# Two places in place of three for the hidden tiles between gelu and the second product, with the low-part products last

## The chip, the cores and the metric

The kernel runs on 1 core of one Trainium2 chip. The metric is the device time of one execution in microseconds (us); lower is better. Engines are named as the profile names them: PE is TensorE, PEld its weight loads, DVE is VectorE, ACT is ScalarE, POOL is GpSimd, SP is SyncE, which here issues only transfers.

## The reference

Four layers follow one another. Each normalises x in 4 channel groups, applies an expert-wise pair of matrix products with a gelu between them, and adds the result to x. Layers 0 and 3 have biases and the tanh gelu, layers 1 and 2 have no biases and the exact gelu.

```python
x = x + _L0_conv_ref(_gn(x), w1, b1, w2, b2)   # x: (2, 8, 512, 256) float32
x = x + _L1_conv_ref(_gn(x), wi, wo)
x = x + _L2_conv_ref(_gn(x), wi, wo)
x = x + _L3_conv_ref(_gn(x), w1, b1, w2, b2)
...
# inside a layer, for each of 8 experts: 2 x 512 tokens, D = 256, F = 1024
h = jax.nn.gelu(jnp.einsum('ebnd,edf->ebnf', xe, w1) + b1)
out = jnp.einsum('ebnf,efd->ebnd', h, w2) + b2
```

## The kernel before

The order is written by hand: each engine has its own program, and semaphores tie them together. There are 32 **groups** g (4 layers x 8 experts). A group has two slabs j of 512 tokens and eight chunks k of 128 hidden columns, so 16 **tiles** n; in most groups they alternate between the slabs (`TILES`). In group 0 all of slab 0 comes first; in the last group slab 0 comes first, and slab 1 follows as two halves of 256 tokens.

To keep fp32 accuracy each operand is held as a high and a low fp32r part, and a product is made of three: high x high, high weight x low, low weight x high. PE's work on a tile is `hidden(n)`: 6 products (two halves c of D, three each) into `hid_ps[:, n % LAG]`, one PSUM bank; and `second(n)`: 6 products from `h_hi` and `h_lo` into `out_ps[:, j, c]`, which collects over the 8 chunks of a slab. `LAG` is both the number of places for hidden tiles (in `hid_ps`, `h_hi` and `h_lo`) and the distance on PE: in step n of its loop PE issues `second(n - LAG)` and then `hidden(n)`. With LAG = 3 four blocks of 6 products stand between `hidden(n)` and `second(n)`.

Between the two, ACT (`gelu`) makes `h_hi` from the bank (L476) and then writes the full-precision gelu back into the bank (L477); DVE (`low_hidden`, L590) subtracts the two and writes `h_lo`. `second(n)` waits for `h_ready`, which `low_hidden(n)` raises.

DVE does other work in fixed places between two `low_hidden`. At each **turn** from one group to the next it empties the sums of the group before:

```python
for n in range(len(TILES)):
    ...
    low_hidden(n)
    ...
    if g > 0:
        if g - 1 > 0 and i == 0:
            evict(g - 1, 0)
        if i == 1:
            evict(g - 1, 1)
```

Here i is the tile's number in its group. `evict` is two adds of a 128x512 bank into x (`add_out`, L603 with a bias, L605 without), and its last one raises `acc_free[j]`. The first `second` of a group that writes slab j's banks again waits for it. In tiles 2 and 3 DVE then takes the finished slabs' statistics (L527, L529) or, in the last layer, turns them for the store (L627). In groups 0 to 2 it also reads x in: statistics (L527), transposes (L546), copies (L552), and the small chain `x_deviations` (L561 to L572) and `x_variances` (L581 to L585), which waits for small products of PE (`spread_means` L414, `spread_vars` L423) that stand at fixed n in PE's loop.

Of the kernel before, what the change touches and what calls it, by code (L numbers as in the profile page):

```python
# [18 lines left out]
C = D // P  # L19
K = F // P  # L20
# [2 lines left out]
Q = P // B  # L23
W = D // Q
HALF = K // 2
LAG = 3
LAYERS = 4
G = E * LAYERS
LAST = G - 1
# [4 lines left out]
GELUS = [ACT.Gelu_apprx_tanh, ACT.Gelu, ACT.Gelu, ACT.Gelu_apprx_tanh]  # L34
# [29 lines left out]
def conv_layers(nc, x, w1s, b1s, w2s, b2s, out):  # L64
# [7 lines left out]
    with ctx:  # L72
        def sb(name, shape, dt=F32):
            return ctx.enter_context(nc.sbuf_tensor(name, shape, dt))

        def pb(name, shape):
            return ctx.enter_context(nc.psum_tensor(name, shape, F32))

        def sem(name):
            return ctx.enter_context(nc.semaphore(name))  # L80
# [7 lines left out]
        w2_hi = sb("w2_hi", [P, K, C, P], F32R)  # L88
        w2_lo = sb("w2_lo", [P, K, C, P], F32R)
        xn_hi = sb("xn_hi", [P, 2, J, C * N], F32R)  # L90
        xn_lo = sb("xn_lo", [P, 2, J, C * N], F32R)
        h_hi = sb("h_hi", [P, LAG, N], F32R)
        h_lo = sb("h_lo", [P, LAG, N], F32R)
        x_cur = sb("x_cur", [P, C * N])
# [24 lines left out]

        hid_ps = pb("hid_ps", [P, LAG, N])  # L120
        out_ps = pb("out_ps", [P, J, C, N])
# [25 lines left out]
        xn_first = sem("xn_first")  # L147
        xn_ready = sem("xn_ready")
        hid_done = sem("hid_done")
        gelu_done = sem("gelu_done")  # L150
        h_ready = sem("h_ready")
        out_done = sem("out_done")
# [213 lines left out]
        @block.tensor  # L366
        def _(pe):
            def hidden(n):
                g, j, k, part = TILES[n]
                t0, t1 = TOKENS[part]  # L370
                if k == 0 and n > 0:
                    pe.wait_ge(xn_ready, J * g + j)
                if k % HALF == 0 and j == 0:
                    pe.wait_ge(w1_ready, 2 * g + k // HALF + 1)
                cols = slice(k * P, (k + 1) * P)
                o = hid_ps[:, n % LAG, 0:t1 - t0]
                for c in range(C):
                    if n == 0:
                        pe.wait_ge(xn_first, c + 1)
                    toks = slice(c * N + t0, c * N + t1)  # L380
                    hi, lo = xn_hi[:, g % 2, j, toks], xn_lo[:, g % 2, j, toks]
                    nc.tensor.matmul(o, w1_hi[:, c, cols], hi, start=(c == 0), stop=False)  # L382
                    nc.tensor.matmul(o, w1_hi[:, c, cols], lo, start=False, stop=False)  # L383
                    mm = nc.tensor.matmul(o, w1_lo[:, c, cols], hi, start=False, stop=(c == C - 1))  # L384
                mm.then_inc(hid_done, 1)

            def second(n):
                g, j, k, part = TILES[n]
                t0, t1 = TOKENS[part]
                if k % HALF == 0 and j == 0:  # L390
                    pe.wait_ge(w2_ready, 2 * g + k // HALF + 1)

                banks = 0 if part == 2 else j
                if k == 0 and g > 0:
                    pe.wait_ge(acc_free[banks], g + (1 if part == 2 else 0))
                pe.wait_ge(h_ready, n + 1)
                hi, lo = h_hi[:, n % LAG, 0:t1 - t0], h_lo[:, n % LAG, 0:t1 - t0]
                for c in range(C):
                    o = out_ps[:, banks, c, 0:t1 - t0]
                    nc.tensor.matmul(o, w2_hi[:, k, c, :], hi, start=(k == 0), stop=False)  # L400
                    nc.tensor.matmul(o, w2_hi[:, k, c, :], lo, start=False, stop=False)  # L401
                    mm = nc.tensor.matmul(o, w2_lo[:, k, c, :], hi, start=False, stop=(k == K - 1))  # L402
                    if k == K - 1:
                        mm.then_inc(out_done, 1)
                if k == HALF - 1 and j == J - 1:
                    mm.then_inc(w2_used, 1)

            def spread_means(job):
                h0, h1, s0, s1 = X_JOBS[job]
                n = (h1 - h0) * (s1 - s0)  # L410
                at = 256 + 32 * job
                pe.wait_ge(x_stats, X_JOB_STATS[job])
                o = small_ps[:, at:at + n].rearrange("p (h s) -> p h s", h=h1 - h0)
                nc.tensor.matmul(o, spread[:, :], x_mv[:, h0:h1, s0:s1, 0], start=True,  # L414
                                 stop=True).then_inc(means_spread, 1)

            def spread_vars(job):
                h0, h1, s0, s1 = X_JOBS[job]
                n = (h1 - h0) * (s1 - s0)
                at = 256 + 32 * job + 16  # L420
                pe.wait_ge(devs_made, job + 1)
                o = small_ps[:, at:at + n].rearrange("p (h s) -> p h s", h=h1 - h0)
                nc.tensor.matmul(o, spread[:, :], x_dev[:, h0:h1, s0:s1], start=True,  # L423
                                 stop=True).then_inc(vars_spread, 1)

            pe.wait_ge(spread_set, 1)
            pe.wait_ge(ident_set, 2)
            for _ in range(2 * WARM_UP):
                nc.tensor.matmul(small_ps[:, 0:P], ident, ident, start=True, stop=True)
            for i in range(2):  # L430
                if i == 0:
                    pe.wait_ge(x_stats, 1)
                else:
                    pe.wait_ge(x_stats, 2)
                mm = nc.tensor.matmul(small_ps[:, 256:257], spread[:, :], x_mv[:, 0, i, 0:1], start=(i == 0),
                                      stop=(i == 1))
            mm.then_inc(means_spread, 1)
            pe.wait_ge(devs_made, 1)
            for i in range(2):
                mm = nc.tensor.matmul(small_ps[:, 272:273], spread[:, :], x_dev[:, 0, i:i + 1], start=(i == 0),  # L440
                                      stop=(i == 1))
            mm.then_inc(vars_spread, 1)
            pe.wait_ge(bias_loaded, 16 * 4)
            n1, n2 = 2 * E * K, 2 * E
            nc.tensor.transpose(bias_ps[:, 0:n1], b1_rows, ident)
            for c in range(C):
                tr = nc.tensor.transpose(bias_ps[:, n1 + c * n2:n1 + (c + 1) * n2], b2_rows[:, c:D:C],
                                         ident[0:n2, 0:n2])
            tr.then_inc(bias_turned, 1)
            for _ in range(WARM_UP):  # L450
                nc.tensor.matmul(hid_ps[:, 0, 0:P], ident, ident, start=True, stop=True)

            for n in range(len(TILES) + LAG):
                if n >= LAG:
                    second(n - LAG)
                if n in (3, PER + 3, 3 * PER + 3):
                    spread_vars({3: 1, PER + 3: 2}.get(n, 3))
                if n < len(TILES):
                    hidden(n)
                if n in (2, 14, 3 * PER - 2):  # L460
                    spread_means({2: 1, 14: 2}.get(n, 3))
# [3 lines left out]
        def _(act):  # L465
            def gelu(n):
                g, j, k, part = TILES[n]
                t0, t1 = TOKENS[part]
                layer, e = divmod(g, E)
                bias = 0.0  # L470
                if layer in BIASED:
                    at = (BIASED[layer] * E + e) * K + k
                    bias = b1_cols[:, at:at + 1]
                o = hid_ps[:, n % LAG, 0:t1 - t0]
                act.wait_ge(hid_done, n + 1)
                nc.scalar.activation(h_hi[:, n % LAG, 0:t1 - t0], o, GELUS[layer], bias=bias)  # L476
                nc.scalar.activation(o, o, GELUS[layer], bias=bias).then_inc(gelu_done, 1)  # L477

            def round_half(g, h, half_of, loaded, rounded):
# [272 lines left out]
```

## Time and profile before

| | |
|---|---|
| median of 3 runs | 1421.62 us (1421.21 to 1421.64) |
| the profiled execution's own time | 1423.76 us |
| its span, first to last instruction | 1421.9 us |
| PE busy | 1411.2 us, 99% of the span |
| DVE busy | 588.6 us, 41% |
| ACT busy | 732.8 us, 52% |
| POOL busy | 629.9 us, 44% |
| mean granted clock of PE | 0.997 of full speed |

The span is read from the profiled execution, whose own time is 2.1 us above the median. An engine's busy share is a mean over the whole span; what an engine waits for is read from the views of single stretches.

### The profile page before, as it was taken

The numbers are of one execution on the slowest core, as the hardware profiler recorded it, in microseconds if no ns is written. First come the engines' busy times: TensorE is split into PE (matmuls) and PEld (weight loads), VectorE is DVE, ScalarE is ACT, GpSimd is POOL, SyncE is SP. The second block draws the span as 40 slices with busy tenths as digits, with TensorE's granted clock in tenths as the row PEclk, the third lists the DMA queues.
The fourth block names the chain that finished last, engine by engine and source line by source line (L and its number), as shares of the span: only waits on it lengthen the run. The fifth ranks groups of instructions, "written<-read, shape, count | busy, mean of one in ns | idle before, by whom it ended". The sixth has DMA issues, their size and how long they took to land.

```text
span 1421.9 us, 16186 instructions
## 1 busy us (share of the span) xinstructions
PE 1411.2 (99%) x6329; PEld 1173.0 (82%) x6329; DVE 588.6 (41%) x956; ACT 732.8 (52%) x1172; POOL 629.9 (44%) x401
## 2 busy tenths in 40 slices
PE   8999999999999999999999999999999999999998
PEld 7888888888888888888888888888888888888888
DVE  5766543344443344432444423444334444234443
ACT  3555555555554454554544544545545555555554
POOL 4455443443724554254542545425543473354420
PEclk9999999999999999999999999999999999999999
DMA  9551111102111021111112112111120331232311
GB/s 216 106 126 45 45 60 35 56 30 59 60 58 31 30 74 45 59 31 58 47 43 60 51 39 60 44 46 59 30 59 30 89 89 42 77 89 66 84 30 30
DMA packets 119117, 85.03 MB, mean 60 GB/s; under 512 B 69744, under 2 KB 102656, under 8 KB 119040
## 3 DMA queue, kind: packets, MB, share of 16 engines
q1 hardware_dynamic: 118304, 83.77, 21.7%
q8 instruction: 50, 0.82, 0.2%
q10 hardware_dynamic: 736, 0.21, 0.1%
q14 instruction: 27, 0.22, 0.1%
HBM read 75.58 MB, written 8.39 MB: 59 GB/s over the span
## 4 chain that ended last, share of the span: by engine, by line
PE 98%; DMA 0%; SPq 0%; DVE 0%; POOL 0%; issue 0%; ACT 0%; DVEq 0%; POOLq 0%
PE hid_ps L382 16%; PE hid_ps L383 16%; PE hid_ps L384 16%; PE out_ps L400 16%; PE out_ps L402 16%; PE out_ps L401 16%; DMA w_raw<-w 0%; SPq L196 0%; POOL w_lo L269 0%; ACT w_hi L482 0%; DVE blocks L627 0%; DVE xn_lo L667 0%; POOL rstd L326 0%; DVE resid L663 0%; DVE resid L603 0%
## 5 line engine op out<-in xcount | busy, mean ns | idle before, releaser
L590 DVE TENSOR_TENSOR h_lo<-hid_ps,h_hi 128x512 fp32r<-128x512 f32 (+1 forms) x520 | 355.1, 683 | 802.9 <-ACT hid_ps L477 802.6
L269 POOL TENSOR_TENSOR w_lo<-w_raw,w_hi 128x1024 fp32r<-128x1024 f32 x128 | 310.0, 2426 | 536.8 <-ACT w_hi L482 533.2
L382 PE MATMUL hid_ps<-xn_hi,w_hi 128*128 128x512 f32 (+1 forms) x1040 | 402.9, 387 | 2.5 <-DVE xn_lo L667 2.4
L383 PE MATMUL hid_ps<-xn_lo,w_hi 128*128 128x512 f32 (+1 forms) x1040 | 402.4, 387 | 0.0
L384 PE MATMUL hid_ps<-xn_hi,w_lo 128*128 128x512 f32 (+1 forms) x1040 | 402.2, 387 | 0.0
L400 PE MATMUL out_ps<-h_hi,w_hi 128*128 128x512 f32 (+1 forms) x1040 | 401.6, 386 | 0.0
L401 PE MATMUL out_ps<-h_lo,w_hi 128*128 128x512 f32 (+1 forms) x1040 | 401.2, 386 | 0.0
L402 PE MATMUL out_ps<-h_hi,w_lo 128*128 128x512 f32 (+1 forms) x1040 | 401.2, 386 | 0.0
L476 ACT ACTIVATE h_hi<-hid_ps,b_cols 128x512 fp32r<-128x512 f32 (+1 forms) x264 | 178.8, 677 | 319.7 <-PE hid_ps L384 319.7
L476 ACT ACTIVATE h_hi<-hid_ps 128x512 fp32r<-128x512 f32 x256 | 153.2, 599 | 351.8 <-PE hid_ps L384 351.8
L382 PEld LDWEIGHTS hid_ps<-xn_hi,w_hi 128*128 128x128 f32 x1040 | 196.0, 188 | 42.8 <-issue 2.6
L384 PEld LDWEIGHTS hid_ps<-xn_hi,w_lo 128*128 128x128 f32 x1040 | 196.0, 188 | 39.6
L383 PEld LDWEIGHTS hid_ps<-xn_lo,w_hi 128*128 128x128 f32 x1040 | 196.0, 188 | 39.3
L402 PEld LDWEIGHTS out_ps<-h_hi,w_lo 128*128 128x128 f32 x1040 | 195.4, 188 | 39.2
L401 PEld LDWEIGHTS out_ps<-h_lo,w_hi 128*128 128x128 f32 x1040 | 195.4, 188 | 39.2
L400 PEld LDWEIGHTS out_ps<-h_hi,w_hi 128*128 128x128 f32 x1040 | 195.3, 188 | 39.3
L477 ACT ACTIVATE hid_ps<-hid_ps,b_cols 128x512 f32<-128x512 f32 (+1 forms) x264 | 169.1, 640 | 0.0
L283 POOL TENSOR_TENSOR xn_lo<-x_cur,xn_hi 128x1024 fp32r<-128x1024 f32 x63 | 151.8, 2409 | 9.6 <-issue 0.4
L477 ACT ACTIVATE hid_ps<-hid_ps 128x512 f32<-128x512 f32 x256 | 151.9, 593 | 0.0
L482 ACT ACTIVATE w_hi<-w_raw 128x1024 fp32r<-128x1024 f32 x128 | 140.0, 1094 | 8.3 <-DMA w_raw<-w 8.3
L276 POOL TENSOR_SCALAR x_cur<-resid,neg_mean,rstd 128x1024 f32<-128x1024 f32 x56 | 67.4, 1204 | 11.4 <-issue 10.7
L527 DVE BATCH_NORM_STATS2 bn<-resid 128x6 f32<-128x512 f32 x108 | 69.5, 686 | 5.3 <-issue 0.4
(69 smaller groups left out, 307.1 us busy)
## 6 DMA issues: line engine op xcount, KB each, us to landing
w_raw<-w SPq DMA_DIRECT2D x128, 512.0 KB, 4.0
out<-blocks SPq DMA_DIRECT2D x60, 128.0 KB, 2.5
blocks<-x SPq DMA_DIRECT2D x32, 128.0 KB, 3.5
resid<-x SPq DMA_DIRECT2D x24, 128.0 KB, 4.6
x<-x SPq DMA_DIRECT2D x8, 128.0 KB, 4.7
out<-blocks SPq DMA_DIRECT2D x6, 64.0 KB, 2.1
out<-blocks ACTq DMA_DIRECT2D x2, 64.0 KB, 2.2
resid<-b ACTq DMA_DIRECT2D x2, 32.0 KB
```

The costliest lines, as they stand in the source:

```text
L269: nc.gpsimd.tensor_tensor(lo, raw, hi.bitcast(F32), ALU.subtract).then_inc(ready, 1)
L283: nc.gpsimd.tensor_tensor(xn_lo[:, g % 2, j, :], x_cur[:, :], xn_hi[:, g % 2, j, :].bitcast(F32), ALU.subtract).then_inc(xn_ready, 1)
L382: nc.tensor.matmul(o, w1_hi[:, c, cols], hi, start=(c == 0), stop=False)
L383: nc.tensor.matmul(o, w1_hi[:, c, cols], lo, start=False, stop=False)
L384: mm = nc.tensor.matmul(o, w1_lo[:, c, cols], hi, start=False, stop=(c == C - 1))
L400: nc.tensor.matmul(o, w2_hi[:, k, c, :], hi, start=(k == 0), stop=False)
L401: nc.tensor.matmul(o, w2_hi[:, k, c, :], lo, start=False, stop=False)
L402: mm = nc.tensor.matmul(o, w2_lo[:, k, c, :], hi, start=False, stop=(k == K - 1))
L476: nc.scalar.activation(h_hi[:, n % LAG, 0:t1 - t0], o, GELUS[layer], bias=bias)
L477: nc.scalar.activation(o, o, GELUS[layer], bias=bias).then_inc(gelu_done, 1)
L482: nc.scalar.activation(hi, raw, ACT.Copy).then_inc(rounded, 1)
L590: nc.vector.tensor_tensor(h_lo[:, n % LAG, 0:t1 - t0], hid_ps[:, n % LAG, 0:t1 - t0], h_hi[:, n % LAG, 0:t1 - t0].bitcast(F32), ALU.subtra ...
```

## The change

`LAG` becomes 2, so there are two places for hidden tiles, and PE issues `second(n)` one step earlier, with two blocks of 6 products between `hidden(n)` and `second(n)`. The first gelu instruction (now L481) raises a new semaphore, `high_done`. `second(n)` is written in two parts: the four products that need only `h_hi` come first and wait for `high_done`; the two that read `h_lo` come last and wait for `h_ready`.

```diff
-LAG = 3
+LAG = 2
...
+        high_done = sem("high_done")
...
-                pe.wait_ge(h_ready, n + 1)
+
+                pe.wait_ge(high_done, n + 1)
                 hi, lo = h_hi[:, n % LAG, 0:t1 - t0], h_lo[:, n % LAG, 0:t1 - t0]
                 for c in range(C):
                     o = out_ps[:, banks, c, 0:t1 - t0]
                     nc.tensor.matmul(o, w2_hi[:, k, c, :], hi, start=(k == 0), stop=False)
-                    nc.tensor.matmul(o, w2_hi[:, k, c, :], lo, start=False, stop=False)
-                    mm = nc.tensor.matmul(o, w2_lo[:, k, c, :], hi, start=False, stop=(k == K - 1))
+                    nc.tensor.matmul(o, w2_lo[:, k, c, :], hi, start=False, stop=False)
+                pe.wait_ge(h_ready, n + 1)
+                for c in range(C):
+                    o = out_ps[:, banks, c, 0:t1 - t0]
+                    mm = nc.tensor.matmul(o, w2_hi[:, k, c, :], lo, start=False, stop=(k == K - 1))
                     if k == K - 1:
                         mm.then_inc(out_done, 1)
...
-                nc.scalar.activation(h_hi[:, n % LAG, 0:t1 - t0], o, GELUS[layer], bias=bias)
+                nc.scalar.activation(h_hi[:, n % LAG, 0:t1 - t0], o, GELUS[layer],
+                                     bias=bias).then_inc(high_done, 1)
```

The order of ACT, DVE and POOL stays as it was. PE's order moves. Its rows at the turn into a group of layer 1, before, from the last product of that group's third `hidden` to the end of its first `second`:

```order
L384 MATMUL hid_ps<-xn_hi,w1_lo 128x512
L400 MATMUL out_ps<-h_hi,w2_hi 128x512 [waits h_ready,acc_free0,w2_ready]
L401 MATMUL out_ps<-h_lo,w2_hi 128x512
L402 MATMUL out_ps<-h_hi,w2_lo 128x512
L400 MATMUL out_ps<-h_hi,w2_hi 128x512
L401 MATMUL out_ps<-h_lo,w2_hi 128x512
L402 MATMUL out_ps<-h_hi,w2_lo 128x512
```

The same `second` now, behind the last product of the group's second `hidden`:

```order
L385 MATMUL hid_ps<-xn_hi,w1_lo 128x512
L402 MATMUL out_ps<-h_hi,w2_hi 128x512 [waits high_done,acc_free0,w2_ready]
L403 MATMUL out_ps<-h_hi,w2_lo 128x512
L402 MATMUL out_ps<-h_hi,w2_hi 128x512
L403 MATMUL out_ps<-h_hi,w2_lo 128x512
L407 MATMUL out_ps<-h_lo,w2_hi 128x512 [waits h_ready]
L407 MATMUL out_ps<-h_lo,w2_hi 128x512
```

So the wait for `acc_free0` stands 12 products earlier behind the group's first `hidden` than it did (12 in place of 24), and the wait for the low part stands four products after the wait for the high part.

At the program's start PE's rows before run from the last product of `hidden(2)` over `spread_means` (L414) and `second(0)` to `spread_vars` (L423):

```order
L384 MATMUL hid_ps<-xn_hi,w1_lo 128x512
L414 MATMUL small_ps<-x_mv,spread 128x2 [waits x_stats]
L400 MATMUL out_ps<-h_hi,w2_hi 128x512 [waits h_ready,w2_ready]
L401 MATMUL out_ps<-h_lo,w2_hi 128x512
L402 MATMUL out_ps<-h_hi,w2_lo 128x512
L400 MATMUL out_ps<-h_hi,w2_hi 128x512
L401 MATMUL out_ps<-h_lo,w2_hi 128x512
L402 MATMUL out_ps<-h_hi,w2_lo 128x512
L423 MATMUL small_ps<-x_dev,spread 128x2 [waits devs_made]
```

Now `second(0)` stands ahead of `hidden(2)`, and between the two small products stands `second(1)`:

```order
L385 MATMUL hid_ps<-xn_hi,w1_lo 128x512
L419 MATMUL small_ps<-x_mv,spread 128x2 [waits x_stats]
L402 MATMUL out_ps<-h_hi,w2_hi 128x512 [waits high_done]
L403 MATMUL out_ps<-h_hi,w2_lo 128x512
L402 MATMUL out_ps<-h_hi,w2_hi 128x512
L403 MATMUL out_ps<-h_hi,w2_lo 128x512
L407 MATMUL out_ps<-h_lo,w2_hi 128x512 [waits h_ready]
L407 MATMUL out_ps<-h_lo,w2_hi 128x512
L428 MATMUL small_ps<-x_dev,spread 128x2 [waits devs_made]
```

So `spread_means` comes 6 products later in PE's program than before, and the `second` behind it reads tile 1, whose `low_hidden` stands on DVE behind the chain that waits for `spread_means`.

## Rows read from the trace of the kernel before

**Rows 1.** The page: busy time by engine, and the chain that ended last, by engine.
```profile
PE 1411.2 (99%) x6329; PEld 1173.0 (82%) x6329; DVE 588.6 (41%) x956; ACT 732.8 (52%) x1172; POOL 629.9 (44%) x401
...
PE 98%; DMA 0%; SPq 0%; DVE 0%; POOL 0%; issue 0%; ACT 0%; DVEq 0%; POOLq 0%
```

**Rows 2.** Waits: engine, line, waited for: us in total, times, longest.
```profile
PE hid_ps L382 <- DVE xn_lo L667: 2.4, 1, 2.4
```

**Rows 3.** Timeline, PE at the turn into group 9: start us, length us, instruction.
```profile
413.19 0.39 PE L400 MATMUL out_ps<-h_hi,w_hi 128*128 128x512 f32 x1
...
413.87 0.39 PE L400 MATMUL out_ps<-h_hi,w_hi 128*128 128x512 f32 x1
...
418.63 0.39 PE L400 MATMUL out_ps<-h_hi,w_hi 128*128 128x512 f32 x1
```

**Rows 4.** Timeline, ACT and DVE at the turn into group 9 (no bias).
```profile
413.39 0.60 ACT L476 ACTIVATE h_hi<-hid_ps 128x512 fp32r<-128x512 f32 x1 [1.63 <-PE hid_ps L384]
...
414.51 0.69 DVE L590 TENSOR_TENSOR h_lo<-hid_ps,h_hi 128x512 fp32r<-128x512 f32 x1 [2.03 <-ACT hid_ps L477]
415.12 1.28 DVE L605 TENSOR_TENSOR resid<-out_ps,resid 128x512 f32<-128x512 f32 x2
```

**Rows 5.** Timeline, PE and DVE at the turn into group 2 (biased).
```profile
108.07 0.39 PE L400 MATMUL out_ps<-h_hi,w_hi 128*128 128x512 f32 x1
...
109.54 0.69 DVE L590 TENSOR_TENSOR h_lo<-hid_ps,h_hi 128x512 fp32r<-128x512 f32 x1 [2.03 <-ACT hid_ps L477]
110.15 1.40 DVE L603 SCALAR_TENSOR_TENSOR resid<-out_ps,b_cols,resid 128x512 f32<-128x512 f32 x2
```

**Rows 6.** Timeline, DVE, PEld and PE where a weight load waits or follows a small product.
```profile
11.30 0.45 DVE L649 TENSOR_SCALAR x_dev<-x_dev,x_mv 128x1 f32<-128x1 f32 x2
...
11.81 0.52 PEld L440 LDWEIGHTS small_ps<-x_dev,spread 128*128 128x128 f32 x4 [1.01 <-DVE x_dev L649]
...
25.57 0.19 PEld L400 LDWEIGHTS out_ps<-h_hi,w_hi 128*128 128x128 f32 x1
...
25.91 0.39 PE L401 MATMUL out_ps<-h_lo,w_hi 128*128 128x512 f32 x1
```

**Rows 7.** Timeline, POOL and PE at the turn into group 25.
```profile
1104.50 4.80 POOL L269 TENSOR_TENSOR w_lo<-w_raw,w_hi 128x1024 fp32r<-128x1024 f32 x2
...
1109.51 0.39 PE L400 MATMUL out_ps<-h_hi,w_hi 128*128 128x512 f32 x1
```

**Rows 8.** Timeline, PE and DVE at the program's start.
```profile
23.65 0.63 PE L382 MATMUL hid_ps<-xn_hi,w_hi 128*128 128x512 f32 x1
25.45 0.28 PE L414 MATMUL small_ps<-x_mv,spread 128*128 128x2 f32 x2
...
25.77 0.16 DVE L561 COPY x_var<-small_ps 128x1 f32<-128x1 f32 x1 [2.30 <-PE small_ps L414]
...
26.86 0.68 DVE L590 TENSOR_TENSOR h_lo<-hid_ps,h_hi 128x512 fp32r<-128x512 f32 x1
```

**Rows 9.** Timeline, PE and DVE in the last group's half tiles.
```profile
1408.90 0.28 PE L400 MATMUL out_ps<-h_hi,w_hi 128*128 128x256 f32 x1
...
1410.65 0.39 DVE L590 TENSOR_TENSOR h_lo<-hid_ps,h_hi 128x256 fp32r<-128x256 f32 x1
...
1414.66 0.28 PE L400 MATMUL out_ps<-h_hi,w_hi 128*128 128x256 f32 x1
...
1415.71 0.42 DVE L590 TENSOR_TENSOR h_lo<-hid_ps,h_hi 128x256 fp32r<-128x256 f32 x1 [1.01 <-ACT hid_ps L477]
```

**Rows 10.** Stretches: us, busy by engine, PEclk, DMA share, GB/s; and two PE waits there.
```profile
10.00:15.00 5.00, 3.57 (x28) 3.34 (x29) 2.72 (x11) 2.15 (x2) 1.89 (x1) 1.00 0.90 190
18.00:20.00 2.00, 1.97 (x4) 1.17 (x5) 1.76 (x4) 0.00 (x0) 0.33 (x1) 0.50 0.94 283
...
11.81 0.61 PE L440 MATMUL small_ps<-x_dev,spread 128*128 128x1 f32 x4 [0.92 <-DVE x_dev L649]
...
18.02 0.77 PE L382 MATMUL hid_ps<-xn_hi,w_hi 128*128 128x512 f32 x1 [2.44 <-DVE xn_lo L667]
```

## The prediction

> **What bounds the kernel now.** I read the page first: PE is busy 99% of the span, and 98% of the chain that ended last is PE [rows 1]. Then the waits: after its start PE waits for nobody but once, 2.4 us ahead of the first `hidden` [rows 2]. So the time is PE's products at their spacing, and the only question is whether the change makes PE wait. For that I read the timeline around a turn. PE issues 24 products from 413.19 to 418.63 [rows 3], so 0.2267 us each and 2.72 for 12. ACT and DVE follow each tile with a fixed delay, and both rest in between (the bracket at the end of their rows) [rows 4].
>
> I write T for the start of the first product behind `hidden(n)`. At 413.19 it stands behind tile 0 of group 9, and the `second` of that tile starts at 418.63, T + 5.44 [rows 3]. That distance is the slack that the change halves: `second(n)` is now due at T + 2.72, and its first low-part product at T + 2.72 + 4 x 0.2267 = T + 3.63.
>
> **A plain tile.** Without bias ACT starts at T + 0.20 and has `h_hi` done at T + 0.80; `low_hidden` runs from T + 1.32 to T + 2.01 [rows 4]. With bias `low_hidden` ends at T + 2.16 [rows 5]. So the high part is 1.9 us early and the low part 1.5 us early: a plain tile costs nothing, from either side, while DVE and ACT come to it in time. In the same sum the low part would be 0.56 to 0.71 us early in the old order of products too, so the new order of products is worth nothing there; it helps only where DVE is late. `high_done` is raised by an instruction that runs anyway, and both waits are met when PE reaches them. The first product of a `second` carries a wait today and starts no later behind its neighbour than others: 413.19 to 413.87 is three spacings [rows 3]. I take 0 for all this.
>
> **The turn.** The group's first `second` also waits for `acc_free`, that is, for two adds that stand on DVE behind `low_hidden` of the group's first tile. Without bias the adds run 415.12 to 416.40, so they end at T + 3.21 [rows 4]; with bias 110.15 to 111.55 against T = 108.07, T + 3.48 [rows 5]. Before, PE came at T + 5.44 and never noticed. Now it comes at T + 2.72, and is 0.49 or 0.76 us too early.
>
> A wait costs more than the lateness. A weight load that waited started 0.06 us behind the end of what it waited for (11.75 to 11.81) [rows 6]. Where no long product covers the load, the next product starts 0.34 after the load's start (25.57 to 25.91) [rows 6]. So the second product starts 0.40 behind the release, where it would have started at T + 2.72 + 0.227. Cost without bias: 3.21 + 0.40 - 2.947 = 0.66; with bias 3.48 + 0.40 - 2.947 = 0.93. The bounds for the restart: 0 (cost 0.49 and 0.76), and twice the excess (0.83 and 1.10).
>
> The page "TensorE: Matmul & The Clock Gate" of the Trainium skill (step 1 of "Step-by-step: what each phase is for") says that PE pulls weight loads ahead of products in flight. If it pulled one through an unmet wait, the restart would nearly vanish, and the turns would cost the lower bound. The trace speaks against it: the load in the row above waited itself.
>
> Behind the waiting product stand the rest of that `second` and the group's third `hidden`; ACT and DVE wait for that one only. The group's second tile is not delayed, since its `hidden` stands ahead of the wait. Its adds, which free slab 1's banks, therefore end 2.72 later than the first ones, at T + 5.93 or T + 6.20, and PE comes for them at T + 5.44 plus the first stall, by the same sum just as they are ready. So one stall per turn, not two. What follows on DVE (statistics, or transposes in the last layer) falls in a step that has grown by the stall.
>
> There are 31 turns. In group 1 only the second adds remain at the turn, with the same sum. Groups 1 to 7 and 25 to 31, all biased: 14 x 0.93 = 13.0. Groups 9 to 23, no bias: 15 x 0.66 = 9.9. Group 8 (gelu without bias, adds with) ends its adds at T + 1.93 + 1.40 = T + 3.33, cost 0.78; group 24 (the other way) at T + 2.08 + 1.28 = T + 3.36, cost 0.81. **Sum of the turns: 24.5 us**; by the bounds 19.2 to 29.8.
>
> The weights are also due 2.72 us earlier at a turn. The tightest is group 25, where POOL ends the first w2 half at 1109.30, with T = 1109.51 [rows 7]; it is due at T + 2.72. No cost.
>
> **The start.** `second(0)` takes the place that `hidden(2)` had, 23.65 to 25.45 [rows 8]; `hidden(2)` then ends at 25.45 + 6 x 0.227 = 26.81, and `spread_means` comes 1.36 later. DVE started its chain 0.32 behind that product's start (25.45 to 25.77), and `low_hidden(1)` 1.09 later [rows 8]. So `low_hidden(1)` runs 28.22 to 28.90. PE loses about 0.23 to the small products (25.45 to 25.91, less one spacing) [rows 6, 8] and has `second(1)`'s four high products behind it at 27.95. Cost: 28.90 + 0.40 - 27.95 - 0.227 = 1.1. DVE's other work on x in group 0 may make one or two more low parts late; I allow 0.4, between 0 and one more wait of 1.1.
>
> **The end.** Half tiles have products 0.12 us apart (12 from 1408.90 take 1.44), so the low part is due at T + 16 x 0.12 = T + 1.92. In the tile at 1408.90 the work of `finish_part` holds `low_hidden` until 1411.04, T + 2.14 [rows 9]. With a restart 0.107 shorter for half the columns (0.29), the cost is 2.14 + 0.29 - 1.92 - 0.12 = 0.4. In the last tile no `hidden` stands between, the low part is due at T + 10 x 0.12 = T + 1.20 and ends at 1416.13, T + 1.47 [rows 9]: 0.4 again. I allow 0.2 for the tile behind the last group's transposes. Together 1.0.
>
> **The sum.** 24.5 + 1.1 + 0.4 + 1.0 = 27.0 us. Nothing is saved: the chain outside PE (the start, the final adds and stores) is untouched, and PE has as many products as before. The profiled execution has 1423.8 us around a span of 1421.9; with 27.0 more it would be 1450.8. Its own time lies 2.1 above the median 1421.62, so the runs should give **1448.6 us**, slower by 1.9%.
>
> **The rivals.**
> *Two stalls per turn.* If the second adds come later than the first by more than 2.72 us, or the restart is longer at the second wait, PE waits for slab 1's banks as well. For it speaks that both sides meet with no slack; against it that the adds of both slabs are 2.72 apart in every turn I read. At 0.3 to 0.7 us for each of 31 turns it adds 9 to 22: 1458 to 1470. Chance 0.10.
> *The clock falls at each turn.* Behind the 2.44 us wait at the start the products ran at a granted clock of 0.50, that is 1.2 GHz in place of 2.4 [rows 10]. The 12 products from 18.02 to 23.65 took 5.63 us in place of 2.72, 2.9 us lost [rows 8, 10]. At 31 turns that would be 90 us on top of the forecast: 1539. Against it: a wait of 0.92 us at 10.9 left the clock at 1.00 [rows 10], and that is as long as the stalls here. The same page of the skill ("A second HAM failure mode: psum-queue depth-cycling") tells of a kernel whose PE paused briefly and often between groups of products, and whose clock swung for it. Here the pauses are 43 us apart. Chance 0.03.
> *Not slower.* PE's spacing, 0.227 in every row of the steady part, would have to fall with the new order of `second`, where four products in a row read the same `h_hi`. All 3120 products of `second` would have to gain 27.0 / 3120 = 8.7 ns each before it decides. Against it: products that share their weights, their data or their bank with the one before have the same spacing as those that share nothing [rows 3]. Then 1422 or less. Chance 0.03, a third of it for a gain beyond 0.2%.
> *The stalls are shorter*, if PE restarts at once and the start and the end cost half: 19.2 + 1.3 = 20.5, 1442. It is the lower end of my own forecast.
>
> **How the numbers follow.** One stall per turn, 0.84 (1442 to 1455 by the bounds of the restart and the allowances); two stalls 0.10; the clock 0.03; not slower 0.03. The range 1442 to 1458 leaves out the clock, most of the second stalls and the case of no loss. A measurement of this kernel can tell about 0.2% (2.8 us) from no change; faster 0.01, within 0.02, slower 0.97.
>
> **What would show it.** In the changed profile PE's wait for `out_ps` with an add as its releaser (L609 or L611) should appear 31 times, 20 to 27 us in all, longer with bias than without; beside it two to five waits of its low-part product on `low_hidden`, under 3 us together, all at the start and the end. Between turns 16 tiles should still take 43.5 us. PEclk should stay at 9 in every slice. A wait on `h_hi` in plain tiles, 62 waits for adds, or another spacing of products would each prove a step wrong.

## The result, and the profile after

The changed kernel takes **1451.07 us** (median of 4 runs, 1450.52 to 1451.52); the kernel before, run beside it, takes 1421.41 (4 runs, 1420.87 to 1421.64). The ratio is 1.0207, with a 95% interval of 1.0195 to 1.0219: slower by 29.7 us, where 27.0 were forecast.

The page shows where it sits: PE's share of the span and of the chain that ended last fall a little [rows 1], though its busy time grows.

```profile
PE 1420.2 (98%) x6329; PEld 1169.3 (81%) x6329; DVE 589.3 (41%) x956; ACT 732.3 (51%) x1172; POOL 629.0 (43%) x401
...
PEclk9999999999999999999999999999999999999999
...
PE 95%; DVE 1%; issue 1%; DVEq 0%; DMA 0%; ACT 0%; SPq 0%; POOL 0%; POOLq 0%
```

The clock is better read from the stretch behind the start than from the 40 digits of a page, since a digit of 9 means 0.9 or more. Its column here (behind POOL's busy time) is 1.00:

```profile
20.00:1440.00 1420.00, 1400.75 (x6217) 1151.41 (x6216) 575.03 (x924) 726.19 (x1163) 623.35 (x391) 1.00 0.21 56
```

PE has as many instructions as before (6329). Its busy time grew by 9 us, because the record of a product that meets a wait is drawn longer (0.47 in place of 0.39 at 425.15 below), and that of the product ahead of it is no longer covered by the next one; the rest of the loss is idle time. The waits of PE and of its weight loads, where the steady part of before had none [rows 2]:

```profile
PEld out_ps L402 <- issue: 28.4, 30, 1.1
PE out_ps L402 <- issue: 16.6, 30, 0.7
PE out_ps L407 <- DVE h_lo L596: 1.7, 3, 0.8
PE out_ps L402 <- DVE resid L609: 0.7, 1, 0.7
```

L402 is the line of the high weights with the high part, the first product of a `second`; L407 is that of the low part. 30 + 1 waits at L402 are the 31 turns. The trace names an add as releaser at one of them only, and "issue", which means nothing that it shows, at 30. Which release it was can be read from the times. The turn into group 9, to be laid beside [rows 3, 4]:

```profile
423.77 1.28 DVE L611 TENSOR_TENSOR resid<-out_ps,resid 128x512 f32<-128x512 f32 x2
...
424.34 0.39 PE L385 MATMUL hid_ps<-xn_hi,w_lo 128*128 128x512 f32 x1
...
425.12 0.19 PEld L402 LDWEIGHTS out_ps<-h_hi,w_hi 128*128 128x128 f32 x1 [0.82 <-issue]
425.15 0.47 PE L402 MATMUL out_ps<-h_hi,w_hi 128*128 128x512 f32 x1 [0.42 <-issue]
425.46 0.40 PE L403 MATMUL out_ps<-h_hi,w_lo 128*128 128x512 f32 x1
...
426.49 1.28 DVE L611 TENSOR_TENSOR resid<-out_ps,resid 128x512 f32<-128x512 f32 x2
...
427.75 0.40 PE L385 MATMUL hid_ps<-xn_hi,w_lo 128*128 128x512 f32 x1
427.82 0.19 PEld L402 LDWEIGHTS out_ps<-h_hi,w_hi 128*128 128x128 f32 x1
427.98 0.40 PE L402 MATMUL out_ps<-h_hi,w_hi 128*128 128x512 f32 x1
...
468.56 0.39 PE L385 MATMUL hid_ps<-xn_hi,w_lo 128*128 128x512 f32 x1
```

The adds end at 423.77 + 1.28 = 425.05, and the weight load of the waiting product starts at 425.12. At the spacing of 0.227 the products behind 424.34 would have started at 424.57 and 424.79; the second one came at 425.46, so the stall is 0.67 us. The last row is the product that stands a whole group after the second row: 44.22 us later, against 43.5 of a group without a turn's stall, so the turn cost some 0.7.

The turn into group 2, with bias, to be laid beside [rows 5], and the same place at the turns into groups 4 and 5:

```profile
111.95 1.40 DVE L609 SCALAR_TENSOR_TENSOR resid<-out_ps,b_cols,resid 128x512 f32<-128x512 f32 x2
112.37 0.39 PE L385 MATMUL hid_ps<-xn_hi,w_lo 128*128 128x512 f32 x1
...
113.42 0.19 PEld L402 LDWEIGHTS out_ps<-h_hi,w_hi 128*128 128x128 f32 x1 [1.09 <-issue]
113.45 0.47 PE L402 MATMUL out_ps<-h_hi,w_hi 128*128 128x512 f32 x1 [0.70 <-issue]
113.76 0.39 PE L403 MATMUL out_ps<-h_hi,w_lo 128*128 128x512 f32 x1
...
201.90 0.39 PE L385 MATMUL hid_ps<-xn_hi,w_lo 128*128 128x512 f32 x1
246.42 0.39 PE L385 MATMUL hid_ps<-xn_hi,w_lo 128*128 128x512 f32 x1
```

Adds end 113.35, load 113.42, second product 113.76 in place of 112.37 + 2 x 0.227 = 112.82: 0.94 us. The period is 246.42 - 201.90 = 44.52, 1.0 over a group without a stall.

At the start, to be laid beside [rows 8]; `small_ps` (in the row at 24.28) is `spread_means`, the rows at L596 are `low_hidden`:

```profile
20.65 0.50 PE L402 MATMUL out_ps<-h_hi,w_hi 128*128 128x512 f32 x1 [0.17 <-POOL w_lo L270]
...
22.01 0.73 PE L407 MATMUL out_ps<-h_lo,w_hi 128*128 128x512 f32 x2 [0.17 <-DVE h_lo L596]
...
24.28 0.16 DVE L567 COPY x_var<-small_ps 128x1 f32<-128x1 f32 x1 [2.33 <-PE small_ps L419]
...
25.36 0.69 DVE L596 TENSOR_TENSOR h_lo<-hid_ps,h_hi 128x512 fp32r<-128x512 f32 x1
...
26.10 0.73 PE L407 MATMUL out_ps<-h_lo,w_hi 128*128 128x512 f32 x2 [0.82 <-DVE h_lo L596]
...
43.16 2.83 DVE L558 COPY resid<-x 128x1024 f32<-128x1024 f32 x1
45.91 0.68 DVE L596 TENSOR_TENSOR h_lo<-hid_ps,h_hi 128x512 fp32r<-128x512 f32 x1
```

`low_hidden(1)` stands behind the statistics' chain, as forecast, and PE lost 1.1 us there. Later in group 0 a copy of x that took 2.83 us held `low_hidden(8)` and cost PE 0.98; tile 5 lost another 0.24. Ahead of these, `second(0)` waited twice, for its weights (20.65) and for its low part (22.01), and lost 0.44 us each time against the plain spacing. At the end, to be laid beside [rows 9]:

```profile
1437.36 0.39 DVE L596 TENSOR_TENSOR h_lo<-hid_ps,h_hi 128x256 fp32r<-128x256 f32 x1
1437.80 0.50 PE L407 MATMUL out_ps<-h_lo,w_hi 128*128 128x256 f32 x2
...
1442.78 0.43 DVE L596 TENSOR_TENSOR h_lo<-hid_ps,h_hi 128x256 fp32r<-128x256 f32 x1 [1.01 <-ACT hid_ps L483]
1443.26 0.51 PE L407 MATMUL out_ps<-h_lo,w_hi 128*128 128x256 f32 x2
```

Each low product starts 0.05 us behind its `low_hidden`: the half tiles wait for it, 1.0 us together with the tile behind the transposes.

**The sum.** From the starts of products, group by group, the 31 turns cost 26.35 us, the stalls at the start 2.3 (1.1 + 0.98 + 0.24) and the end 1.0: 29.65, beside the 29.66 between the medians. That these meet so closely is luck: the two waits of `second(0)` are not among them, and the spans of the profiled executions differ by 26.8 (1448.7 - 1421.9). The start's share is the least certain; e7 below shows why. A firmer figure comes from e3, whose turns cost nothing: it is 3.1 us above the kernel before (1424.34 - 1421.23), which is the start and the end together.

### The profile page after: what moved, and what is told of

Same layout as the page of the kernel before. It is cut to its first block, busy times and chain, and to the rows that moved or that the text cites. A ratio compares the mean times of both kernels' runs of the same rounds, so it can differ in the third digit from the quotient of the medians.

```text
span 1448.7 us, 16186 instructions
## 1 busy us (share of the span) xinstructions
PE 1420.2 (98%) x6329; PEld 1169.3 (81%) x6329; DVE 589.3 (41%) x956; ACT 732.3 (51%) x1172; POOL 629.0 (43%) x401
## 4 chain that ended last, share of the span: by engine, by line
PE 95%; DVE 1%; issue 1%; DVEq 0%; DMA 0%; ACT 0%; SPq 0%; POOL 0%; POOLq 0%
PE out_ps L402 16%; PE out_ps L407 16%; PE hid_ps L383 16%; PE hid_ps L385 16%; PE hid_ps L384 16%; PE out_ps L403 16%; DVE resid L558 0%; DMA w_raw<-w 0%; DVE h_lo L596 0%; SPq L197 0%; DVE bn L533 0%; DVEq L534 0%; ACT h_hi L481 0%; POOL w_lo L270 0%; DVE resid L609 0%
## 5 line engine op out<-in xcount | busy, mean ns | idle before, releaser
L596 DVE TENSOR_TENSOR h_lo<-hid_ps,h_hi 128x512 fp32r<-128x512 f32 (+1 forms) x520 | 355.0, 683 | 830.8 <-ACT hid_ps L483 830.4
L402 PE MATMUL out_ps<-h_hi,w_hi 128*128 128x512 f32 (+1 forms) x1040 | 403.8, 389 | 17.4 <-issue 16.6
L481 ACT ACTIVATE h_hi<-hid_ps,b_cols 128x512 fp32r<-128x512 f32 (+1 forms) x264 | 178.7, 677 | 337.2 <-PE hid_ps L385 337.2
L481 ACT ACTIVATE h_hi<-hid_ps 128x512 fp32r<-128x512 f32 x256 | 153.2, 599 | 363.4 <-PE hid_ps L385 363.4
L407 PE MATMUL out_ps<-h_lo,w_hi 128*128 128x512 f32 (+1 forms) x1040 | 317.8, 387 | 1.9 <-DVE h_lo L596 1.7
L402 PEld LDWEIGHTS out_ps<-h_hi,w_hi 128*128 128x128 f32 x1040 | 195.3, 188 | 69.9 <-issue 28.4
L407 PEld LDWEIGHTS out_ps<-h_lo,w_hi 128*128 128x128 f32 x1040 | 193.9, 188 | 43.5 <-DVE h_lo L596 4.0
```

The costliest lines, as they stand in the source:

```text
L407: mm = nc.tensor.matmul(o, w2_hi[:, k, c, :], lo, start=False, stop=(k == K - 1))
L596: nc.vector.tensor_tensor(h_lo[:, n % LAG, 0:t1 - t0], hid_ps[:, n % LAG, 0:t1 - t0], h_hi[:, n % LAG, 0:t1 - t0].bitcast(F32), ALU.subtra ...
```

## The experiments

The theory: the loss is the wait for `acc_free` at each turn, and follows from the distance of two tiles alone. The rivals: the number of places, the new order of products, another of the three waits (`high_done`, the weights), and for longer waits the clock.

**e1, the distance alone.** The kernel before with one number changed; the products keep their old order.

```diff
-LAG = 3
+LAG = 2
```

> LAG is 2, the products of second stand in the old order and all of them wait for h_ready. Theory (the turn's wait is for the adds, the order of products only hides late low parts at the start and the end): the 31 turns cost what they cost with the whole change, about 26.4 us, since the adds end 0.5 to 0.8 us behind the low part; at the tiles of group 0 and of the last group whose low part is late each wait grows by up to four products (0.91 us, 0.48 for half tiles), 5 to 8 such tiles: 1454 to 1457 us. Rival (the new order is worth nothing): 1451, within 1 us of the changed kernel. Rival (the wait for h_ready ahead of the high products stalls plain tiles): over 1480.

Measured: 1454.93 us (1454.43 to 1455.89) beside 1421.23, ratio 1.0234 (1.022 to 1.0248). PE's waits for `out_ps`:

```profile
PE out_ps L400 <- issue: 16.6, 30, 0.7
PE out_ps L400 <- DVE h_lo L590: 5.4, 6, 1.9
```

The first row is that of the changed kernel, to the tenth. The turns add up to 26.26 us, against 26.35. So the new order of products has no part in them. It is worth 3.9 us (1454.93 - 1451.07), and the second row shows where: at the start and at the end the whole `second` now waits for the low part, which costs some 2 us more at each of the two (by the starts of PE's products and the ends of the spans).

**e2, the order alone.** The changed kernel with the distance put back.

```diff
-LAG = 2
+LAG = 3
```

> LAG stays 3, the products of second stand in the new order with the two waits. Theory: PE's spacing does not depend on the order and both waits are met, so 1421.4, within 1 us of the kernel before. Rival (the order or the second wait has a price or a gain per product): 1 ns on each of 3120 products would show as 3 us, so below 1419 or above 1424.

Measured: 1421.65 us (1421.15 to 1422.4), ratio 1.0001 (0.9993 to 1.001). PE has no wait for `out_ps` at all. With three tiles of distance the new order neither costs nor brings anything: `high_done` is free, and the spacing of products is unchanged, which is the end of the rival in which four products that read the same `h_hi` run closer.

**e3, the adds first.** The changed kernel with the adds of the group before put ahead of `low_hidden` of the tile at the turn on DVE.

```diff
+                if g - 1 > 0 and i == 0:
+                    evict(g - 1, 0)
+                if g > 0 and i == 1:
+                    evict(g - 1, 1)
                 low_hidden(n)
...
-                    if g - 1 > 0 and i == 0:
-                        evict(g - 1, 0)
-                    if i == 1:
-                        evict(g - 1, 1)
```

> The whole change, but at a turn DVE runs both pairs of adds ahead of low_hidden of the same tile in place of behind it. PE has ended the sums that the adds read 1.4 us before that low part can start, so acc_free rises before PE comes for it. Theory (31 stalls on acc_free are the cost): they vanish, 1451.1 less 26.4 = 1424.7 us, between 1423 and 1427, what is left being the start and the end. Rival (part of the turn's stall is the low part, the high part, the weights or the wait for three semaphores): 1432 or more. Rival (the adds ahead delay low_hidden and the stall moves to h_ready): 1440 or more.

Measured: 1424.34 us (1424.03 to 1425.39), ratio 1.0021 (1.0012 to 1.003). All that is left of PE's waits for `out_ps`:

```profile
PE out_ps L407 <- DVE h_lo L596: 1.5, 2, 0.8
```

No turn stalls any more: PE reaches the same product of each group with the same delay from group 1 to group 31. Only the place of the two pairs of adds at a turn was changed, and 26.7 of the 29.7 us are gone, so the wait that ended last at a turn was the one for the adds, whatever the trace wrote beside it. The turn into group 9:

```profile
413.39 1.27 DVE L611 TENSOR_TENSOR resid<-out_ps,resid 128x512 f32<-128x512 f32 x2
415.51 0.69 DVE L596 TENSOR_TENSOR h_lo<-hid_ps,h_hi 128x512 fp32r<-128x512 f32 x1 [0.84 <-ACT hid_ps L483]
...
416.91 0.39 PE L402 MATMUL out_ps<-h_hi,w_hi 128*128 128x512 f32 x1
```

The low part is not pushed back by the adds: they run in time in which DVE had rested for ACT (2.03 us ahead of `low_hidden` in [rows 4], 0.84 here). `low_hidden` still ends at 416.20, 0.71 us ahead of the first product of that `second`, as in a plain tile; over all turns the tile of slab 0 has 0.56 to 0.71 us in hand, and 0.26 at the turn into group 3. So by these rows the old order of products would be in time here too; that combination was not run. What remains, some 3 us, is the start and the end.

**e4, three places at a distance of two.** `hid_ps`, `h_hi` and `h_lo` keep three places; `second` still follows two tiles behind.

```diff
 LAG = 2
+PLACES = 3
...
-                nc.scalar.activation(h_hi[:, n % LAG, 0:t1 - t0], o, GELUS[layer],
+                nc.scalar.activation(h_hi[:, n % PLACES, 0:t1 - t0], o, GELUS[layer],
```

> The whole change, but hid_ps, h_hi and h_lo keep three places while second still follows two steps behind hidden. Theory (the distance on PE makes the stall, the number of places does not): same as the changed kernel, 1451 within 1 us. Rival (a missing place makes PE wait): back near 1421 to 1425 us.

Measured: 1451.13 us (1450.33 to 1451.32), ratio 1.0205 (1.019 to 1.0221), the time of the changed kernel. The wait:

```profile
PE out_ps L403 <- issue: 16.6, 30, 0.7
```

The missing place costs nothing beside the shorter distance.

**e5, the first slab's adds first.** As e3, but only the adds for slab 0 move ahead of `low_hidden`; those for slab 1 stay behind it.

```diff
+                if g - 1 > 0 and i == 0:
+                    evict(g - 1, 0)
                 low_hidden(n)
...
-                    if g - 1 > 0 and i == 0:
-                        evict(g - 1, 0)
```

> The whole change, but only slab 0's adds run ahead of low_hidden; slab 1's stay behind it, one tile later. Theory (each slab's adds alone are late by the same amount, and one stall a turn covers both): the stall moves from the group's first second to its second one, at the same price, 0.95 to 1.0 with bias and 0.7 without: 1451, between 1449.5 and 1452; the waits of 31 turns are then all those of a product that waits for slab 1's adds. Rival (only the first second of a group stalls, by its place or its three semaphores): about 1425.

Measured: 1448.6 us (1448.37 to 1449.33) beside 1421.55, ratio 1.0192 (1.0175 to 1.0209).

```profile
PE out_ps L402 <- DVE resid L609: 9.0, 14, 0.7
PE out_ps L402 <- DVE resid L611: 6.2, 16, 0.5
```

The stall moved by one tile, to slab 1's banks, at nearly the same price: 0.95 us with bias and 0.68 without. So the second adds are as late for an undisturbed PE as the first, and one stall hides the other. Now the trace names the add at all 30 waits, and slab 1's first product waits for two semaphores, not three. The time lies below what was expected, 1449.5 to 1452, for two reasons that the trace shows: group 31's first two tiles belong to the same slab, so nothing waits there (30 turns, 24.16 us in all), and the stall is about 0.04 us shorter in the others. 0.98 + 30 x 0.04 = 2.2; the medians lie 2.5 apart.

**e6, the adds a tile later.** The adds for slab 0 move behind the group's second tile, so that PE should wait 2.72 us longer at 30 turns.

```diff
-                    if g - 1 > 0 and i == 0:
+                    if g - 1 > 0 and i == 1:
                         evict(g - 1, 0)
```

> The whole change, but at 30 turns slab 0's adds run one tile later, ahead of slab 1's. They end 2.72 us later, and PE waits for them with slab 1's adds following in time. Theory (the stall is lateness plus restart, the clock stays): 30 times 2.72 more, 1451.1 plus 81.6 = 1532.7, between 1529 and 1537, with the granted clock at 1.00 in the steady part. Rival (a wait of 3 us and more at each turn lets the clock fall as the 2.4 us wait at the start did in the trace of before): up to 2.9 us more a turn, 1540 to 1620, with PEclk below 9 in slices.

Measured: 1592.26 us (1591.22 to 1593.8), ratio 1.1203 (1.1186 to 1.122), with a mean granted clock of 0.955. The wait is as long as it was meant to be:

```profile
PE out_ps L402 <- issue: 98.2, 30, 3.4
```

But 26.35 + 30 x 2.72 = 108 us should have been lost at the turns, and it was 169. The stretches behind one wait (length, then busy time of PE, PEld, DVE, ACT and POOL, granted clock, DMA share, GB/s), the rows of that turn, and the run as a whole behind its start:

```profile
216.00:219.00 3.00, 3.00 (x7) 2.34 (x8) 1.11 (x2) 0.00 (x0) 1.17 (x1) 0.50 0.16 29
219.00:225.00 6.00, 6.00 (x27) 4.96 (x26) 2.69 (x5) 3.52 (x5) 2.16 (x1) 0.98 0.20 73
```

```profile
214.39 2.72 DVE L609 SCALAR_TENSOR_TENSOR resid<-out_ps,b_cols,resid 128x512 f32<-128x512 f32 x4
...
215.89 0.76 PE L402 MATMUL out_ps<-h_hi,w_hi 128*128 128x512 f32 x1 [3.42 <-issue]
216.46 0.63 PE L403 MATMUL out_ps<-h_hi,w_lo 128*128 128x512 f32 x1
216.88 0.63 PE L402 MATMUL out_ps<-h_hi,w_hi 128*128 128x512 f32 x1
```

```profile
20.00:1580.00 1560.00, 1459.32 (x6195) 1194.12 (x6194) 574.21 (x922) 724.91 (x1160) 623.00 (x391) 0.95 0.19 51
```

Behind a wait of 3.42 us PE's products come 0.42 us apart in place of 0.227, at a granted clock of 0.50 (1.2 GHz), and some 3 us later they are back at 1.00 (2.4 GHz). That is (169 - 108) / 30 = 2.0 us for each turn on top of the wait, in the mean; from turn to turn it is 1.5 to 2.9 us. The theory's 1532.7 without the clock fell, and the rival's time held. The rival's sign did not: the page has a 9 in all 40 slices here as well, as each slice of 40 us averages a short stretch at 0.50 away. The prediction had priced this event at 2.9 us from a row of the start. The Trainium skill, "TensorE: Matmul & The Clock Gate" (section "HAM oscillation — how this bites in real kernels"), tells of a kernel that falls to the low clock anew at each of its waits; this trace agrees, with 0.50 behind each of the 30 waits of 3.1 to 3.4 us.

**e7, the kernel before once more.** Unchanged, to see how much of its start is chance.

> The kernel before, a second time, for its profile. Theory (the first profiled execution had an unlucky start, its first 14 products at half clock, which most executions do not have): span near 1419.5, the time near 1421.4, the first product of hidden at 17 to 18.5 us and most of the first dozen products at 0.23 us. Rival (the start is the same in every execution): span 1421.9 and again 0.43 us a product to 24.5 us.

Measured: 1422.27 us, one run, with a span of 1420.5. Its stretches from 15 us on:

```profile
15.00:18.00 3.00, 3.00 (x16) 3.00 (x16) 2.16 (x5) 0.00 (x0) 0.58 (x2) 0.50 1.05 229
18.00:20.00 2.00, 2.00 (x7) 1.23 (x7) 1.83 (x4) 0.00 (x0) 0.76 (x1) 0.75 0.95 322
20.00:24.00 4.00, 3.84 (x19) 3.15 (x18) 3.58 (x9) 3.72 (x6) 3.12 (x2) 1.00 0.55 170
```

Here PE had no wait of 2.44 us ahead of the first `hidden`, and its clock was back at 1.00 by 20 us, where the execution that the prediction read still had 0.50 between 18 and 20 [rows 10]. In the steady part it runs 1.4 us ahead of that execution. The theory held for the first products (the first at 17.75 us, seven of the next eleven spacings at 0.23); the span missed its 1419.5 by 1.0, and PE waited 0.8 us ahead of `spread_vars`, where the first execution had no such wait. So the start of one and the same kernel differs by 1.4 us between two executions, and a forecast made against one profile carries that.

No version beat the kernel before. Of those with two places e3 comes nearest, with one place fewer in PSUM and 3 us more.

## Why the prediction was right, and where a term was off

- **Where the loss sits: shown.** One stall at each of 31 turns, on slab 0's banks at 30 of them and on slab 1's at the turn into group 1, because `second` comes 2.72 us earlier to adds that stand behind `low_hidden`. e1 and e4 keep the distance of two and have the loss; e2 goes back to a distance of three and has none; e3 moves the adds and has 3 us of it left.
- **The first stall: right.** 0.67 measured against 0.66 without bias, 0.94 against 0.93 with bias. The restart, 0.40 behind the release, came from [rows 6], and the turn into group 9 shows it again (425.05 to 425.46). The weight load at 425.12 had waited itself, as the prediction took it: no load was pulled through an unmet wait, so the lower bound of 19.2 was not reached.
- **The sum of the turns: mis-sized, 26.35 in place of 24.5.** The first stalls were sized well: at the 30 turns from group 2 on they take 23.8 us, and 23.6 were forecast for these. The step that failed is the one behind them, that the rest of the turn comes at the plain spacing and the second adds "by the same sum just as they are ready". There another 1.0 us is lost in the products between the stall and slab 1's first product, 0.2 at that product's own wait and 0.3 behind it. In the turn into group 9 the product ahead of the second wait came at 427.75, where 425.46 + 10 x 0.2267 = 427.73 was due, and the one behind that wait at 427.98, one spacing later. e5 loses as much behind its one stall, 0.03 us a turn, where no second wait for adds follows. Why products come some 0.03 us late behind a stall stays open.
- **The start: 2.3 in place of 1.1 + 0.4.** The 1.1 for `second(1)` was right. The allowance of 0.4 for DVE's other work on x was too small; the copy of 2.83 us alone cost 0.98. That is within the bound named for it (one more wait of 1.1), but with tile 5's 0.24 the 1.22 is over it. The two waits of `second(0)`, 0.44 each, were not named; "no cost" for the weights holds at the turns and not there. What these two cost against the kernel before is not known, as its own start differs between executions.
- **The end: 1.0, as forecast, in part by luck.** The gaps between PE's products come to 0.97, but the kernel before has 0.21 of such gaps in its last tile. The chain behind PE, which the prediction called untouched, is 0.25 longer (5.23 us from the start of the last product in place of 4.98): both halves of the sum now end with the last two products, so the first add starts 0.20 behind the start of the last product (1443.68), where it stood 0.03 ahead of it before.
- **The base.** The profile of before, 1.4 us late from its start, made the span's difference 1448.7 - 1421.9 = 26.8; against e7's span it is 28.2, and between medians 29.7. The forecast's 27.0 was set on the median, so the misses at turns and start appear in full there.
- **The signs.** 31 waits, and 16.6 + 0.7 us of PE's idle time. The forecast of 20 to 27 us held for the loss and not for the idle time, since the stretched record of the waiting product takes the rest. The releaser was to be an add; it was written so once. The low-part waits came as told: three, 1.7 us. PEclk stayed at 9, but this sign could not have told: e6's page has the same line at a mean clock of 0.955. The 1.00 from 20 to 1440 us tells. A group without its turn's stall takes the forecast 43.5 us still.
- **The clock rival: wrong for this change, right for a longer wait.** Stalls with 0.42 to 0.70 us of idle time did not lower the clock; those of 3.1 to 3.4 us in e6 did. The argument against it (0.92 us had left the clock at 1.00 [rows 10]) was the right row.
- **Two stalls per turn:** none, as forecast, but closely. e5 shows that the second wait is there and is only covered by the first.

## What to carry to other kernels

How many tiles ahead PE must run was set here by the longest chain that it meets, two adds queued behind another instruction at every sixteenth tile, and not by the plain tile, which had 1.5 us to spare. Before a place is given up or bought, ask what stands ahead of the releasing instruction on its own engine: moving the adds by one position (e3), into time in which DVE was waiting anyway, was worth 26.7 us at no cost in memory. And read a wait's releaser from the times where the trace names none: when a wait has several semaphores, an experiment that moves one release settles it. Nor is a page's clock digit enough to rule the clock out: in e6 it reads 9 throughout, with some 60 us lost to the clock.

## What the runs showed of the hardware that was not expected

30 waits of 3.1 to 3.4 us cost 61 us more than their own length, because the granted clock fell to 0.50 behind each, 2.0 us a turn in the mean, while 31 waits of 0.42 to 0.70 us left it at 1.00. At a first product that waits for three semaphores the weight load started 0.07 us behind the end of the adds (30 turns), at one that waits for two 0.05 us (group 1, and 30 turns of e5), and the trace named the releaser only at the latter; the two also differ in their place in the group, so the number of semaphores is not shown to be the cause. The clock of the first 24 us differs between two executions of the same kernel (0.50 and 0.75 between 18 and 20 us).
